# A two-half attention kernel: the work at the change of halves put in another order, with two small reorderings in every group of four heads

## The diff under test

It alters the order of work and moves work between places; nothing is computed differently.

- At the first set of the second half VectorE does the joins 0 and 1 right after the last right-hand residue, ahead of two of the left residues, and the half's last four output projections (pair 15, chunk 1) and their additions go into the following set V0.
- The residue of P5's right side is made in the tail of the first half; those of P1 and the first right sum stand later in the set ahead of it.
- The square root of the norm moves from V1 to Q0 on ScalarE; scaling and adding x move from V1 and Q0 to the end of Q0 and into Q1 on VectorE.
- In every quad: at G01 join 1 stands ahead of `gate_value`; at Q0 `out_hi` stands behind `snap_copy(n, 2)`.

The loads on the SyncE list are not edited. Part of that list is `for w in range(6, NSETS)`, where at w == SETS + 2 it waits for `out_done` to reach KH * PAIRS before it loads `xst` and goes on to the weights of the set SETS + 3.

```diff
--- before.py
+++ after.py
@@ -125,6 +125,8 @@
         return 2 * (n // 8), pos - Q2
     if pos in (V0, V1) and n % SETS >= 8:
         return 2 * (n // 8) - 1, pos - V0
+    if n == SETS + V0:
+        return PAIRS // 2 - 1, 1
     return None
 
 
@@ -796,8 +798,9 @@
                 sum_squares(2 * half, bank_s)
                 if half == 1:
                     rank(0)
-                for k in range(KH):
-                    project_out(pair, 1, k)
+                if half == 1:
+                    for k in range(KH):
+                        project_out(pair, 1, k)
                 sum_squares(2 * half + 1, bank_o)
                 if half == 1:
                     transpose_a(2)
@@ -1042,7 +1045,7 @@
                 else:
                     act.wait_ge(h_stored, 64)
                 if pair == PAIRS // 2:
-                    act.wait_ge(x1_done, 2 * CPH)
+                    act.wait_ge(x1_done, 2)
                 act.activation(go_hi[:, h % 2, c, :], t1[:, :], ACT.Copy).then_inc(goh_done, 1)
 
             def form_first(i):
@@ -1120,34 +1123,34 @@
                 else:
                     for j in (P6, P2, P7, P3):
                         right_hi(1, j)
+                    prepare(n, "a")
+                    prepare(n, "b")
                 mixed_out(n, 1)
                 if n != SETS:
                     prepare(n, "b")
-                if n % 8 == Q0:
-                    out_hi(n // 8 * 2)
                 if n % 8 == G01 and n % SETS:
                     out_hi(n // 8 * 2 - 1)
                 snap_copy(n, 2)
+                if n % 8 == Q0:
+                    out_hi(n // 8 * 2)
                 if n == SETS:
                     right_hi(1, P4)
-                    prepare(n, "a")
-                    prepare(n, "b")
                 mixed_out(n, 2)
                 prepare(n, "c")
                 prepare(n, "d")
-                if n == SETS + V1:
+                if n == SETS + Q0:
                     root(0)
                 form(n, 0)
                 mixed_out(n, 3)
                 if h is not None:
                     square(2 * h)
                     gate_hi(2 * h)
-                if n == SETS - 1:
-                    right_hi(1, P5)
                 form(n, 1)
                 prepare(n, "e")
                 form(n, 2)
                 form(n, 3)
+                if n == SETS - 1:
+                    right_hi(1, P5)
 
             def tail(half):
 
@@ -1371,6 +1374,8 @@
             def gate_lo(u):
                 h, c = u // 2, u % 2
                 dve.wait_ge(goh_done, u + 1)
+                if h // 2 == PAIRS // 2:
+                    dve.wait_ge(x1_done, 2 * CPH)
                 dve.tensor_tensor(go_lo[:, h % 2, c, :], t1[:, :], go_hi[:, h % 2, c, :].bitcast(F32),
                                   ALU.subtract).then_inc(go_done, 1)
 
@@ -1443,21 +1448,26 @@
                 if n == SETS:
                     pair = PAIRS // 2 - 1
                     add_out(pair, 0, 0)
+                    right_sum(1, 1)
                     add_out(pair, 0, 1)
-                    right_sum(1, 1)
                     add_out(pair, 0, 2)
                     right_lo(1, P6)
+                    right_sum(1, 2)
                     add_out(pair, 0, 3)
                     right_lo(1, P2)
-                    add_out(pair, 1, 0)
-                    right_sum(1, 2)
-                    add_out(pair, 1, 1)
+                    right_sum(1, 3)
                     right_lo(1, P7)
-                    add_out(pair, 1, 2)
                     right_lo(1, P3)
-                    right_sum(1, 3)
-                    add_out(pair, 1, 3)
+                    prepare(n, "a")
+                    prepare(n, "b")
                     right_lo(1, P4)
+                    join(n, 0)
+                    join(n, 1)
+                    prepare(n, "c")
+                    prepare(n, "e")
+                    join(n, 2)
+                    mean(0, bank_s)
+                    return
                 if before is not None:
                     gate_value(2 * before + 1)
                 prepare(n, "_")
@@ -1467,14 +1477,12 @@
                 if before is not None:
                     gate_lo(2 * before + 1)
                 prepare(n, "a")
-                if n == SETS + Q0:
+                if n == SETS + Q1:
                     scale_o(1, 0)
-                    scale_o(1, 1)
-                if n == SETS - 1:
-                    right_lo(1, P1)
-                    right_sum(1, 0)
                 added(n, P5)
                 prepare(n, "b")
+                if n == SETS + Q1:
+                    scale_o(1, 1)
                 if n % 8 == Q0:
                     out_lo(n // 8 * 2)
                 if n % 8 == V0 and n % SETS > 8:
@@ -1486,30 +1494,33 @@
                     mask(2 * h + 1)
                 added(n, P2)
                 prepare(n, "d")
+                if n % 8 == G01:
+                    join(n, 1)
                 if h is not None:
                     gate_value(2 * h)
-                join(n, 1)
+                if n % 8 != G01:
+                    join(n, 1)
                 added(n, P7)
+                if n == SETS - 1:
+                    right_lo(1, P1)
+                if n == SETS + Q1:
+                    add_x(1, 0)
+                    add_x(1, 1)
                 if h is not None:
                     gate_lo(2 * h)
                 prepare(n, "e")
                 join(n, 2)
+                if n == SETS - 1:
+                    right_sum(1, 0)
                 added(n, P3)
                 added(n, P4)
-                if n == SETS - 1:
-                    right_lo(1, P5)
-                if n == SETS:
-                    mean(0, bank_s)
                 if n == SETS + V0:
                     mean(1, bank_o)
-                if n == SETS + V1:
+                if n == SETS + Q0:
                     scale_o(0, 0)
                     scale_o(0, 1)
                     add_x(0, 0)
                     add_x(0, 1)
-                if n == SETS + Q0:
-                    add_x(1, 0)
-                    add_x(1, 1)
 
             def tail(half):
 
@@ -1517,6 +1528,8 @@
                 pair = last // 2
                 gate_value(2 * last - 1)
                 add_out(pair - 1, 1, 0)
+                if half == 0:
+                    right_lo(1, P5)
                 mask(2 * last)
                 add_out(pair - 1, 1, 1)
                 mask(2 * last + 1)
```

## The program it belongs to

```python
x = x + attn(cond(x, cond_weights, itok_B_0_15), qkv_w, out_w, gate_w, norm_w)
x = x + ffn(cond2(x, ..., itok_B_2_6), real_weight, bias)

def attn(hidden_states, qkv_w, out_w, gate_w, norm_w):      # 2048 tokens, 512 hidden, 32 heads of 128
    qkv = silu(hidden_states @ qkv_w.T)                      # q, k, v of each head
    # per sequence of 32 tokens: one block, so the state is zero
    scores = einsum("bhnd,bhmd->bhnm", q, k) * diag_decay
    attn = einsum("bhnm,bhmd->bhnd", scores, v)
    xf = attn * rsqrt(mean(attn * attn, -1) + 1e-5)          # over all 4096 channels
    normed = norm_w * xf
    gate = sigmoid(hidden_states @ gate_w.T)
    return (gate * normed) @ out_w.T
```

## The kernel as it stood

| | us |
|---|---|
| median of 3 runs | 2447.32 |
| lowest, highest | 2446.82, 2447.43 |
| the profiled execution | 2446.27 |
| span of its profile | 2444.5 |
| TensorE busy (share of the span) | 2387.1 (98%) |
| VectorE busy | 1424.1 (58%) |
| ScalarE busy | 1125.1 (46%) |
| GpSimd busy | 726.2 (30%) |

### One profiled run, no edit

The page is one execution under the profiler, slowest core; times in us unless marked ns, Lnnn a source line. Parts: engine busy times, 40 slices in busy tenths (PEclk is TensorE's granted clock), DMA queues, the critical chain, the costliest instruction groups (busy, mean ns, idle before and its releaser), DMA issues.

```text
span 2444.5 us, 41402 instructions
## 1 busy us (share of the span) xinstructions
PE 2387.1 (98%) x16350; PEld 2002.0 (82%) x16350; DVE 1424.1 (58%) x2034; ACT 1125.1 (46%) x1913; POOL 726.2 (30%) x785
## 2 busy tenths in 40 slices
PE   6999999999999999999999999999999899999998
PEld 5888888888888887788878888888887788888887
DVE  4555555556555557655555556565555555565558
ACT  4545455555455455645454555554454322222223
POOL 5223233323323222323232333233234421111111
PEclk9999999999999999999999999999999999999999
DMA  3211111111111112211111111111114222221122
GB/s 131 82 43 55 46 52 49 46 55 38 55 58 54 46 63 98 80 46 55 37 55 46 55 46 47 55 38 56 64 38 147 67 68 59 56 58 52 52 69 78
DMA packets 98216, 146.39 MB, mean 60 GB/s; under 512 B 6768, under 2 KB 76272, under 8 KB 97136
## 3 DMA queue, kind: packets, MB, share of 16 engines
q1 hardware_dynamic: 90096, 119.93, 15.0%
q0 software_dynamic: 7936, 23.86, 3.3%
HBM read 135.38 MB, written 8.39 MB: 59 GB/s over the span
## 4 chain that ended last, share of the span: by engine, by line
PE 52%; DVE 5%; ACT 2%; issue 2%; DMA 0%; POOL 0%; DVEq 0%; ACTq 0%; POOLq 0%
PE bank L373 16%; PE bank L375 15%; PE bank L374 15%; PE bank L728 2%; DVE s_lo L1319 1%; PE bank L714 1%; PE bank L842 1%; PE bank L960 1%; PE bank L958 1%; DVE t L1368 0%; ACT snap L1014 0%; DVE tg L1346 0%; PE bank L940 0%; DVE vt L1346 0%; PE bank L815 0%
## 5 line engine op out<-in xcount | busy, mean ns | idle before, releaser
L373 PE MATMUL bank<-t_hi,s_hi 128*128 128x512 f32 x1330 | 540.9, 407 | 19.2 <-DVE tg L1346 6.8
L375 PE MATMUL bank<-t_hi,s_lo 128*128 128x512 f32 x1330 | 521.9, 392 | 0.0
L374 PE MATMUL bank<-t_lo,s_hi 128*128 128x512 f32 x1330 | 521.2, 392 | 0.0
L1014 ACT ACTIVATE snap<-bank 128x512 f32<-128x512 f32 x381 | 227.3, 597 | 310.6 <-PE bank L375 310.5
L1319 DVE TENSOR_TENSOR s_lo<-raw,s_hi 128x512 fp32r<-128x512 f32 x381 | 323.6, 860 | 73.4 <-ACT s_hi L996 72.4
L1386 DVE TENSOR_TENSOR acc<-acc,bank 128x512 f32<-128x512 f32 x240 | 164.8, 687 | 281.6 <-PE bank L375 281.3
L519 POOL TENSOR_TENSOR sq_acc<-sq_acc,sq 128x512 f32<-128x512 f32 x124 | 166.3, 1341 | 544.3 <-ACT sq L1034 544.3
L373 PEld LDWEIGHTS bank<-t_hi,s_hi 128*128 128x128 f32 x1330 | 250.6, 188 | 91.2 <-issue 22.2
L503 POOL TENSOR_TENSOR raw<-raw 128x256 f32<-128x256 f32 x127 | 101.2, 796 | 679.5 <-DMA raw<-set_w_dram 679.5
L375 PEld LDWEIGHTS bank<-t_hi,s_lo 128*128 128x128 f32 x1330 | 250.4, 188 | 54.3
L374 PEld LDWEIGHTS bank<-t_lo,s_hi 128*128 128x128 f32 x1330 | 250.9, 189 | 45.6 <-issue 0.2
(11 more groups left out here) (147 smaller groups left out, 4374.6 us busy)
## 6 DMA issues: line engine op xcount, KB each, us to landing
raw<-set_w_dram SPq DMA_DIRECT2D x127, 512.0 KB, 3.9
raw_o<-out_w_dram SPq DMA_DIRECT2D x32, 512.0 KB, 4.5
fraw<-ffn_w_dram SPq DMA_DIRECT2D x33, 256.0 KB, 2.7
mb<-misc_dram SPq DMA_DIRECT2D x32, 129.0 KB, 4.2
acc<-x_tok_dram SPq DMA_DIRECT2D x4, 1024.0 KB, 5.9
xst<-x_t_dram SPq DMA_DIRECT2D x4, 1024.0 KB, 11.7
out_dram<-res SPq DMA_DIRECT2D x16, 256.0 KB, 2.0
h_spill_dram<-hst SPq DMA_DIRECT2D x4, 512.0 KB, 4.6
```

Source lines behind the costliest of these rows:

```text
L373: pe.matmul(dst, w_h, x_h, start=first, stop=False, skip_group_check=open_bank)
L374: pe.matmul(dst, w_h, x_l, start=False, stop=False, skip_group_check=open_bank)
L375: return pe.matmul(dst, w_l, x_h, start=False, stop=last, skip_group_check=open_bank)
L1014: act.activation(snap[:, i, :], bank_of(n, "bcb"[i])[:, :], ACT.Copy).then_inc(snapped, 1)
```

## Timing with the edit

Slower: a run takes 0.72% more time than it did.

| | before | after |
|---|---|---|
| median, us | 2447.07 (4 runs) | 2464.95 (4 runs) |
| lowest, highest, us | 2446.5, 2447.43 | 2462.88, 2466.34 |
| span of the profile, us | 2444.5 | 2463.9 |
| TensorE busy, us | 2387.1 | 2381.3 |

The change made the kernel slower by 17.9 us: ratio 1.0072, 95% interval 1.006 to 1.0084. The forecast was 8 us faster. TensorE's busy time hardly moved; it waits more.

What follows compares the result with a forecast made beforehand. TensorE was taken to bound the kernel, with only its idle time and low clock to be won. Terms: -4.5 + 0.5 - 5.2 - 1.1 + 1.5 + 0.2 + 0.5 = -8.1 us, so 2439.2 us, range 2433 to 2445.5.

Steps and rivals of the forecast that it cites:

- +0.5 us in all: Q0 of the quads: the weights' split, output weights' residue and join 1 come one snapshot later; +0.5 us, not -3.
- the 3.9 us of snapshot waits: Short TensorE waits for a snapshot, 5.7 - 1.8 = 3.9 us together, mostly at Q0.
- -4.5 us: G01 in the quads: join 1 ahead of the gated value removes 14 short waits for the gate's join, -4.5 us.
- -4.1 us: Change of halves: the terms -5.2, -1.1, +1.5, +0.2 and +0.5 us (the root at Q0) together.
- its 2 us for the weights: Q0 at the change of halves: weights load behind xst, TensorE waits about 2 us; +0.2 against the 1.8 us snapshot wait.
- The largest, -5.2 us: Change of halves: the 3.57 us wait behind scaling and adding x goes, with 1.6 us lost to low clock behind it.
- The 2.27 us wait: P4 at the change of halves: VectorE loses about 3.3 us of work ahead of it, so this wait grows, +1.5 us.
- the waits of 1.84 and 1.11 us: Change of halves: the 1.8 us snapshot wait goes with the root; the 1.1 us wait for the other qk join goes.
- The strongest way to the other side: Late Q0 weights: TensorE waits 10 us more, clock drops; P4's join costs 0.5 us in 16 quads; 2457 us; slower 0.09.

## Looking back

### Why the prediction was wrong

The kernel became 17.9 us slower, where 8.1 us faster was forecast. Each of the three parts was put into the kernel before alone: the reordering at Q0 cost 10.5 us, that at G01 3.3 us, the work at the change of halves 4.4 us. The sum, 18.2 us, is the measured loss within the noise, so no interplay shows.

**The main cause is the reordering at Q0, which cost 10.5 us.** The prediction saw that join 1 would come later with the weights' split and the output weights' residue, and gave it +0.5 us in all. The step that failed is the size of this term. By its own words, a delay of one snapshot (0.60 us) with P4 right behind, 15 quads give some 9 us, less the 3.9 us of snapshot waits. Before the change there was no slack at Q0:

```profile
304.66 0.86 ACT L996 ACTIVATE s_hi<-raw 128x768 fp32r<-128x768 f32 x1
305.56 0.96 DVE L1319 TENSOR_TENSOR s_lo<-raw,s_hi 128x768 fp32r<-128x768 f32 x1 [0.41 <-ACT s_hi L996]
306.43 1.28 DVE L1346 TENSOR_TENSOR qk<-bank,snap 128x512 f32<-128x512 f32 x2
...
307.77 0.50 PE L373 MATMUL bank<-t_hi,s_hi 128*128 128x512 f32 x1
```

ScalarE's split of the last weight group, VectorE's residue of it and joins 0 and 1, and TensorE's P4 follow one another. With the reordering ScalarE first stands idle 0.27 us for the product to be copied, copies it, and only then does out_hi (the rounded part of the output weights, 1.33 us) and the split (0.83 us). Counted from P4 of G01, the split and the residue then begin 0.4 us later in the quad, and TensorE's P4 waits 0.74 to 1.34 us in each of 15 quads (the sixteenth Q0 lies at the change of halves).

The 0.4 us are only part of it. With this reordering alone P4's wait was 1.26 to 1.34 us in 8 of the 15 quads and 0.74 to 0.76 in 7. In all 8 the residue began 0.01 to 0.10 us behind an addition of GpSimd and took 1.47 to 1.55 us; in all 7 it began first and took 0.96. A quad of the second kind took 114.07 us, one of the first 114.6, against 113.66 before: 7 times 0.4 and 8 times 0.9 or 1.0 us are the 10.5 us. So some 4 us of the loss come from the residue having been pushed to the moment at which GpSimd starts on newly loaded weights, which the prediction did not think of. The Trainium skill, "SBUF — State Buffer" (section "SBUF: two separate sides"), says that an operation of VectorE with two SBUF inputs and one of GpSimd that reads SBUF exclude each other for a whole instruction; the 1.47 to 1.55 us agree with that rule.

The proof that ScalarE's order is the cause is a single swap: with out_hi behind the snapshot and out_lo (the output weights' residue) behind join 1 the kernel took 2453.5 us; with ScalarE's split put ahead of out_hi as well, 2433.2 us. The swap takes away both the delay and the meeting with GpSimd, so the two shares were not separated by a run. That out_lo on VectorE held the joins is not so: with it moved away VectorE idled 2.15 us for the split instead, and P4's waits stayed (the median fell from 2457.8 to 2453.5 us, of which the traces show 1.0 us, at the change of halves).

**At G01 the forecast was -4.5 us: the 0.33 us waits of P4 would go.** They went, and the kernel was 3.3 us slower. The step that failed is that nothing else would end as late. The gated value, its rounded part on ScalarE (go_hi), its residue (go_lo), join 2, the forms and the square on ScalarE, the next gated value and a weight residue make one chain that ends at P6 of the next set. Before the change P6 already began with that residue:

```profile
268.94 1.29 DVE L1319 TENSOR_TENSOR s_lo<-raw,s_hi 128x512 fp32r<-128x512 f32 x1
...
269.87 0.28 PE L375 MATMUL bank<-s_hi,t_lo 128*128 128x256 f32 x1
270.29 0.39 PE L373 MATMUL bank<-s_hi,t_hi 128*128 128x256 f32 x1
```

P6 starts 0.42 us behind the matmul ahead of it where the spacing is 0.12 us, a delay that is too short to be listed as a wait. Join 1 put ahead of the gated value makes the chain 0.3 us longer, and the quad with it (113.66 to 113.95 us). Shown by cutting the chain: with join 2 also ahead of go_lo the 1.0 us waits vanished, a quad took 112.84 us and the kernel 2436.3 us.

**At the change of halves the forecast was -4.1 us; alone the part cost 4.4 us.** The prediction had the cause of the loss and mis-sized it. It said that the weights of Q0 would wait for the moved projections and stand behind xst, at a price of about 2 us. They cost 7.0 us: with SyncE's wait two sets later the same part took 2444.6 us and not 2451.7. Three things were missed. The load was to go out near 977 behind xst; it went out at 981.14, behind xst at 979.12. It landed 9.8 us later, at 990.93, where the same load before the change took 4.1 us (963.70 to 967.84); from 980 to 988 the DMA engines had no idle time (share 0.98 to 1.01). And the first to miss the weights is not a product of Q0 but P4 of V1, since VectorE and ScalarE have Q0's split in their lists ahead of V1's joins and forms. TensorE stood still for 6.57 us, and the clock was 0.50 (the 1.2 GHz level) from 994 to 998 and 0.77 over the next four us.

With that removed the part is worth -2.6 us (0.9988, 0.9979 to 0.9998). The forecast without its 2 us for the weights is -6.1 us, so the other terms were too good as well. The largest, -5.2 us, failed: the 3.57 us wait behind scaling and adding x did go from Q0, but 2.88 us came back at P4 of Q1, where that work now stands, with four us at a clock of 0.57 behind it. The 2.27 us wait did not grow by 1.5 us (it is 1.97), but new waits of 2.34, 0.60 and 0.48 us stand near it. What was won are the waits of 1.84 and 1.11 us, as forecast, and the clock from 964 to 972, 1.00 and not 0.79, which no term had.

**The strongest way to the other side** was the right list of causes, late weights and a later P4 at each Q0, with 2457 us. It still lay 8 us below the result and was given 9 parts in 100, since the stretches at Q0 were priced by guess at 0.5 us and not by laying out the three lists; the meeting with GpSimd and the chain at G01 were not in it.

### What to carry to other kernels

Before an instruction is moved back by one place on an engine that works in order, write down what stands behind it on that engine and which engine has its own queue blocked on that: at Q0 a split of 0.83 us that began 0.4 us later held back a residue and the joins and cost 10.5 us over 15 repeats; with that split kept ahead and the other two instructions, with their residue, moved back alone the kernel was 14.8 us faster. Look as well at what the later instruction will run beside: there the residue met GpSimd's addition in 8 of 15 quads and took 1.5 us in place of 0.96. When a short wait on the bound engine is to be removed, look for the next start that is late by less than the profile lists, for that chain takes its place. When work that signals a semaphore is moved later, search the loads' list for waits on it, since all loads behind such a wait move too.

### What the runs showed of the hardware

A listed wait understates what it costs TensorE. With the 0.24 us waits at Q0 gone (out_hi behind ScalarE's split, out_lo behind join 1) a quad took 113.02 us and not 113.66: 0.64 us for 0.24 listed, and TensorE's other late starts in the quad are the same in both traces. The rows before show why:

```profile
304.31 0.39 PE L375 MATMUL bank<-t_hi,s_lo 128*128 128x512 f32 x1
304.93 0.47 PE L373 MATMUL bank<-t_hi,s_hi 128*128 128x512 f32 x1 [0.24 <-ACT snap L1014]
305.24 0.39 PE L374 MATMUL bank<-t_lo,s_hi 128*128 128x512 f32 x1
```

Matmuls start every 0.23 us but each is shown 0.39 us long, so 0.16 us of lateness hide in the overlap: the start at 304.93 is 0.39 us late, not 0.24. The next start is 0.31 us on, another 0.08. P4 of the same set has no wait listed at all, yet its second start (308.11) comes 0.34 us behind its first, another 0.11. Together that is 0.58 of the 0.64 us. The Trainium skill, "Perfetto Trace Analysis" (section "Tensor Engine Instruction (MATMUL, LD_WEIGHTS)"), states that the end of a matmul in a profile is estimated and not observed; in these rows each end lies behind the next start, which is in line with it, and the spacing of starts is what to read. In the same way, removing the 14 waits listed as 0.32 us at P4 of G01 and the chain behind them won 11.3 us, not 4.5: 0.81 us a quad, since P4's first start had been 0.48 us late, P6's 0.29, and the start behind each another 0.1.

VectorE and GpSimd hinder each other in both directions. With the reordering at Q0 alone, VectorE's 128x768 residue took 1.49 us when GpSimd's addition had started 0.06 us ahead of it (192.31 and 192.37), and so it was in all 8 quads in which GpSimd was first, 1.47 to 1.55 us. In a quad in which VectorE was first, its residue took 0.96 us and GpSimd's addition 1.45 us in place of 0.74:

```profile
421.61 0.96 DVE L1319 TENSOR_TENSOR s_lo<-raw,s_hi 128x768 fp32r<-128x768 f32 x1
421.72 1.45 POOL L503 TENSOR_TENSOR raw<-raw 128x256 f32<-128x256 f32 x1 [20.30 <-DMA raw<-set_w_dram]
```
